# A gated product moved from VectorE to ScalarE and GpSimd, with another order in each chunk

### What does this kernel compute?

```python
xr, gate = jnp.split(x @ W_in.T, 2, axis=-1)
xr = xr + t_emb[:, None, :]
xc = jax.nn.silu(causal_depthwise_conv4(xr, W_conv) + b_conv)
xn = layernorm(xc) * ln_g + ln_b
Bm, Cm, dt = jnp.split(xn @ W_xproj.T, 3, axis=-1)
dt = jnp.tanh(dt @ W_dt.T + b_dt) * 0.01
Ad = 1.0 + dt * -jnp.tanh(A_log)
Bd = Bm * jnp.minimum(jnp.linalg.norm(xn, axis=-1, keepdims=True), 1.0)
def step(h, inputs):
    ad, bd, xt, ct = inputs
    h = jnp.clip(h * ad[:, :, None] + bd[:, :, None] * xt[:, None, :], -10.0, 10.0)
    return h, jnp.einsum('bd,bdh->bh', ct, h)
y = scan(step) + D * xn
return x + (y * jax.nn.silu(gate)) @ W_out.T
```

### What was edited?

ScalarE copies y from its PSUM bank into a new SBUF tile `ysb`, and GpSimd multiplies that with the gate. VectorE does so for the last chunk only, as before. On TensorE, in each chunk, both first taps of the convolution come ahead of the coefficients, `token_coef` ahead of `turn_back`, `turn_y` behind y group 0, `row_coef` ahead of taps 2 and 3, and `project_out` behind y group 1. ScalarE begins a chunk with the copy of y, and its other work is reordered as the diff shows.

```diff
--- before.py
+++ after.py
@@ -445,7 +447,7 @@
             def skip(i, k):
 
                 if from_chunk(i, k, 2):
-                    pe.wait_ge(s_ygs, num(i, k, 1, -1))
+                    pe.wait_ge(s_ys, num(i, k, 1, -1))
                 for m in range(MT):
                     mm = pe.matmul(py[k % 2][:, 128 * m:128 * m + 128], xnT[k % 2][:, m, :], ddiag[:, m, :],
                                    start=(m == 0), stop=False)
@@ -524,23 +526,21 @@
                 skip(i, k)
                 if c + 2 < NCH:
                     conv(i, k + 2, 0)
+                    conv(i, k + 2, 1)
+                if c + 1 < NCH:
+                    token_coef(i, k + 1)
+                    turn_back(i, k + 1, pv[0])
+                y_group(i, k, 0)
                 if c >= 1:
                     turn_y(i, k - 1)
                 if c + 1 < NCH:
-                    turn_back(i, k + 1, pv[0])
-                    token_coef(i, k + 1)
-                if c + 2 < NCH:
-                    conv(i, k + 2, 1)
-                y_group(i, k, 0)
+                    row_coef(i, k + 1)
                 if c + 2 < NCH:
                     conv(i, k + 2, 2)
+                    conv(i, k + 2, 3)
+                y_group(i, k, 1)
                 if c >= 1:
                     project_out(i, k - 1)
-                if c + 2 < NCH:
-                    conv(i, k + 2, 3)
-                if c + 1 < NCH:
-                    row_coef(i, k + 1)
-                y_group(i, k, 1)
                 gate(i, k, min(3, NCH - c))
                 if c == NCH - 1:
                     filler(pc, 2)
@@ -640,14 +640,6 @@
                     dve.wait_ge(s_yg, num(i, k, 4, s // 4 - 1))
                 dve.tensor_scalar(h[:, s % 8, half], pre[:, half], -CLIP, CLIP, ALU.max, ALU.min).then_inc(s_h[e], 1)
 
-            def gated(i, k):
-
-                dve.wait_ge(s_yg, num(i, k, 4, 4))
-                dve.wait_ge(s_sg, num(i, k, 1, 1))
-                if from_chunk(i, k, 1):
-                    dve.wait_ge(s_yt, num(i, k))
-                dve.tensor_tensor(yg[:, :], py[k % 2][:, :], sg[:, :], ALU.mult).then_inc(s_ygs, 1)
-
             def pair(i, fixed=None):
                 for k in range(2):
                     c = 4 if fixed is None else 2 * fixed + k
@@ -656,8 +648,6 @@
                             scan_pre(i, k, s, e)
                         for e in range(2):
                             scan_clip(i, k, s, e)
-                        if s == 2 and c >= 1:
-                            gated(i, k - 1)
 
 
             dve.memset(h[:, 7, :], 0.0).then_inc(s_zero, 1)
@@ -844,6 +834,12 @@
                     act.wait_ge(s_ygs, num(i, k))
                 act.activation(sg[:, :], pg[:, :], ACT.Silu).then_inc(s_sg, 1)
 
+            def y_out(i, k):
+                act.wait_ge(s_yg, num(i, k, 4, 4))
+                if from_chunk(i, k, 1):
+                    act.wait_ge(s_ygs, num(i, k))
+                act.activation(ysb[:, :], py[k % 2][:, :], ACT.Copy).then_inc(s_ys, 1)
+
             def y_by_channel(i, k):
                 act.wait_ge(s_yt, num(i, k, 1, 1))
                 if from_chunk(i, k, 1):
@@ -858,42 +854,39 @@
 
             def steps(i, k, c):
                 if c >= 1:
-                    scale_v(i, k, 5)
+                    y_out(i, k - 1)
+                scale_v(i, k, 5)
                 if c + 2 < NCH:
                     window(i, k + 2)
                 if c + 1 < NCH:
                     xn_by_channel(i, k + 1, pv[0])
-                if c >= 1:
-                    scale_v(i, k, 6)
-                    scale_v(i, k, 7)
+                scale_v(i, k, 6)
+                scale_v(i, k, 7)
+                scale_v(i, k, 8)
                 if c + 1 < NCH:
+                    spread_tokens(i, k + 1)
                     square(i, k + 1, pv[0])
-                scale_v(i, k, 8)
                 if c >= 1:
                     y_by_channel(i, k - 1)
-                if c + 1 < NCH:
-                    spread_tokens(i, k + 1)
                 scale_v(i, k, 9)
                 scale_v(i, k, 10)
+                if c + 1 < NCH:
+                    round_weights(i, k + 1)
+                    step_size(i, k + 1)
+                    xn_by_token(i, k + 1, pv[0])
                 scale_v(i, k, 11)
-                if c + 1 < NCH:
-                    xn_by_token(i, k + 1, pv[0])
                 scale_v(i, k, 12)
-                if c >= 1:
-                    output(i, k - 1)
-                scale_v(i, k, 13)
                 if c + 2 < NCH:
                     conv_silu(i, k + 2)
+                scale_v(i, k, 13)
                 scale_v(i, k, 14)
                 if c + 2 < NCH:
                     row_mean(i, k + 2)
+                    row_variance(i, k + 2)
+                if c >= 1:
+                    output(i, k - 1)
                 if c + 1 < NCH:
-                    step_size(i, k + 1)
                     row_coef_out(i, k + 1)
-                if c + 2 < NCH:
-                    row_variance(i, k + 2)
-                if c + 1 < NCH:
-                    round_weights(i, k + 1)
                 scale_v(i, k, 15)
                 gate_silu(i, k)
                 if c + 1 < NCH:
@@ -1000,7 +993,19 @@
                     pool.wait_ge(s_pre[1], read)
                 pool.tensor_scalar(ad[k % 2][:, :], th[:, :], acol[:, 0:1], 1.0, ALU.mult, ALU.add).then_inc(s_ad, 1)
 
+            def gated(i, k):
+
+                copied, gates, turned = ready_values(pool, num(i, k, 1, 1), num(i, k, 1, 1), num(i, k))
+                pool.wait_ge(*READY)
+                pool.wait_ge(s_ys, copied)
+                pool.wait_ge(s_sg, gates)
+                if from_chunk(i, k, 1):
+                    pool.wait_ge(s_yt, turned)
+                pool.tensor_tensor(yg[:, :], ysb[:, :], sg[:, :], ALU.mult).then_inc(s_ygs, 1)
+
             def roots(i, k, c):
+                if c >= 1:
+                    gated(i, k - 1)
                 if c + 1 < NCH:
                     cap_root(i, k + 1)
                     decay(i, k + 1)
```

More of the change, by code:

```diff
@@ L143, in build @@
         sg = sb("sg", [128, DI])
+        ysb = sb("ysb", [128, DI])
         yg = sb("yg", [128, DI])
@@ L211, in build @@
         s_dx = sem("s_dx")
+        s_ys = sem("s_ys")
         s_ygs = sem("s_ygs")
```

### Where does the old version spend its time?

How to read it: one execution, slowest core, us unless ns; L and a number is a source line. 1 busy time by engine, 2 the same in 40 slices (tenths; PEclk the granted TensorE clock), 3 DMA queues, 4 the chain that set the end, 5 groups by cost and what they waited for, 6 DMA issues and landing times.

```text
span 664.4 us, 16672 instructions
## 1 busy us (share of the span) xinstructions
PE 628.9 (95%) x4449; PEld 421.5 (63%) x4449; DVE 644.3 (97%) x2116; ACT 542.0 (82%) x1373; POOL 123.2 (19%) x197
## 2 busy tenths in 40 slices
PE   8999999999999999999999999999999999999867
PEld 6666676566667666667666667666666766666423
DVE  6699999999999999999999999999999999999995
ACT  4598988888988888888888888888898888888742
POOL 0122212212211212220221221221221121222000
PEclk9999999999999999999999999999999999999889
DMA  4378678876778877678887777887677987675880
GB/s 149 101 176 216 189 180 205 227 183 175 185 182 213 214 185 193 176 180 199 213 205 180 184 180 184 214 212 196 170 186 176 220 214 193 179 182 158 207 207 16
DMA packets 74089, 123.00 MB, mean 185 GB/s; under 512 B 8336, under 2 KB 20904, under 8 KB 74040
## 3 DMA queue, kind: packets, MB, share of 16 engines
q1 hardware_dynamic: 74048, 122.57, 73.1%
HBM read 109.92 MB, written 12.58 MB: 184 GB/s over the span
## 4 chain that ended last, share of the span: by engine, by line
DVE 80%; issue 8%; PE 5%; ACT 3%; DMA 2%; ACTq 0%; SPq 0%; DVEq 0%
DVE pre L633 52%; DVE h L641 25%; DVE yg L649 3%; ACT xv L839 2%; DMA xv<-xn_scratch 1%; PE pg L338 1%; PE py L559 1%; PE pc L348 1%; ACT zx L800 1%; DMA xn_scratch<-xn 1%; PE pc L364 1%; PE pv L442 0%; PE py L461 0%; PE pv L515 0%; PE pv L384 0%
## 5 line engine op out<-in xcount | busy, mean ns | idle before, releaser
L633 DVE SCALAR_TENSOR_TENSOR pre<-h,ad,xv 128x256 f32<-128x256 f32 x760 | 331.2, 475 | 0.2
L839 ACT ACTIVATE xv<-xv,bc 128x512 f32<-128x512 f32 x380 | 269.8, 749 | 23.9 <-DMA xv<-xn_scratch 23.7
L641 DVE TENSOR_SCALAR h<-pre 128x256 f32<-128x256 f32 x1024 | 248.6, 284 | 0.0
L461 PE MATMUL py<-h,cw 128*32 128x512 f32 x1024 | 137.2, 608 | 7.2 <-DVE h L641 7.2
L348 PEld LDWEIGHTS pc<-diag,xr 128*128 128x128 f32 x992 | 122.7, 192 | 26.9 <-issue 25.2
L348 PE MATMUL pc<-diag,xr 128*128 128x128 f32 x992 | 135.8, 280 | 0.1
L633 DVE SCALAR_TENSOR_TENSOR pre<-h,ad,pv 128x256 f32<-128x256 f32 x264 | 114.3, 473 | 2.8 <-PE pv L428 2.7
L338 PEld LDWEIGHTS pg<-xt,win 128*128 128x128 f32 x512 | 60.2, 193 | 24.5 <-issue 24.5
L1001 POOL TENSOR_SCALAR ad<-th,acol 128x16 f32<-128x16 f32 x32 | 34.0, 1061 | 206.5 <-ACT th L811 166.9
L338 PE MATMUL pg<-xt,win 128*128 128x128 f32 x512 | 65.9, 282 | 0.0
L473 PE MATMUL pg<-wgate,xtb 128*128 128x512 f32 x128 | 63.4, 618 | 0.0
(11 more groups left out here) (103 smaller groups left out, 720.3 us busy)
## 6 DMA issues: line engine op xcount, KB each, us to landing
xv<-xn_scratch SPq DMA_DIRECT2D x380, 256.0 KB, 4.9
xn_scratch<-xn SPq DMA_DIRECT2D x32, 256.0 KB, 2.0
xt<-in_xT SPq DMA_DIRECT2D x32, 128.0 KB, 4.6
xtb<-in_xT SPq DMA_DIRECT2D x32, 128.0 KB, 5.3
out<-fin SPq DMA_DIRECT2D x32, 128.0 KB, 4.9
win<-in_w_in SPq DMA_DIRECT2D x1, 512.0 KB, 3.9
wgate<-in_w_gate SPq DMA_DIRECT2D x1, 512.0 KB, 3.9
wout<-in_w_out SPq DMA_DIRECT2D x1, 512.0 KB, 4.8
```

Source lines behind the costliest of these rows:

```text
L461: mm = pe.matmul(py[k % 2][32 * q:32 * q + 32, :], c_of[:, 128 * r + 32 * q:128 * r + 32 * q + 32], h[:, (4 * r + q) % 8, :], start=False, ...
L633: dve.scalar_tensor_tensor(out=pre[:, half], in0=h[:, (s - 1) % 8, half], scalar=ad[k % 2][:, s:s + 1], in1=v[:, half], op0=ALU.mult, op1= ...
L641: dve.tensor_scalar(h[:, s % 8, half], pre[:, half], -CLIP, CLIP, ALU.max, ALU.min).then_inc(s_h[e], 1)
L839: act.activation(xv[j][:, n, :], xv[j][:, n, :], ACT.Copy, scale=bc[j][:, s:s + 1]).then_inc(s_v, 1)
```

### What were the times without the change?

| what | value |
|---|---|
| median of the runs | 665.8 us |
| profiled execution: own time / span | 666.14 us / 664.4 us |
| granted TensorE clock, mean | 0.995 |
| busy: PE / DVE / ACT / POOL | 628.9 (95%) / 644.3 (97%) / 542.0 (82%) / 123.2 us (19%) |
| chain that ended last: DVE / issue / PE / ACT | 80% / 8% / 5% / 3% |
| DVE gated product, 128x512 from PSUM and SBUF, x31 | 681 ns each |
| ACT window, three copies in the chunk at 301.97 us: first start to last end | 1.05 us (0.60, 0.41, 0.26) |
| PE waiting for the gated product before `turn_y` (x30) | 20.7 us in all |

### What was predicted before the run?

VectorE was taken to bound the kernel before, at 19.73 us a chunk; the change closes a ScalarE-TensorE ring of 8.3 + 11.7 = 20.0 us, thirty chunks adding 7 us. Predicted 673 us, range 656 to 683.

### Faster or slower?

New time over old: 1.0158, so slower.

| | before | after |
|---|---|---|
| median of the runs | 665.79 us | 676.46 us (673.58 to 677.59) |
| ratio | | 1.0158, 95% interval 1.0143 to 1.0172: slower |
| profiled execution: own time / span | 666.14 / 664.4 us | 677.59 / 675.8 us |
| busy: PE / DVE / ACT / POOL | 628.9 / 644.3 / 542.0 / 123.2 us | 635.5 / 641.7 / 549.0 / 150.6 us |
| mean granted TensorE clock | 0.995 | 0.987 |

The chain that ended last, from the page of after: VectorE's 80% has become TensorE's 82%, with ScalarE's window and its scaling of v among the rest.

The account below looks back on a forecast made before the run.

Parts of the forecast that it names:

- VectorE set the pace before: Kernel before the change: VectorE bounds it, a chunk lasting 19.73 us, the distance of two gated products.
- 31 products of 0.60 us: Gated products taken off VectorE in 31 chunks: 18.6 us less if VectorE went on setting the pace.
- 647 and 19.13: Kernel of about 647 us and chunk of 19.13 us, if VectorE still set the pace without the gated product.
- a ring of 20.0 us: Last y group to next, through ScalarE and TensorE: 8.3 + 11.7 us, 0.25 more than now; thirty chunks add 7 us.
- two terms: ScalarE's part from last y group's start through the spreading, about 8.3 us, and TensorE's work after it, 11.7 us.
- the sum: Y group 1.06, copy 0.60, window 1.05, xn 1.51, scalings 2.67, spreading 1.69: 8.6, about 8.3 less overlaps; plus TensorE's 11.7 us.
- TensorE's part: Row coefficients to the next last y group: 11.84 us before, some 0.15 of it waiting for VectorE.
- Where TensorE waits: At the row coefficients, which can form only after ScalarE spreads the tokens, about 8.3 us after the last y group starts.
- VectorE's gain: Time freed on VectorE by losing the gated product, 0.60 us a chunk, turns into waiting for the step products.
- VectorE's slack: VectorE's spare time should absorb what GpSimd's wide product disturbs; that product is wanted only after y group 0.
- 673: Predicted time of the changed kernel in us, range 656 to 683; slower by over 0.3% given 0.65.
- The strongest way to a faster kernel: ScalarE and TensorE overlap more in the ring than starts show: 19.3 us gives about 653 us; faster given 0.25.

### Why was the prediction right, and where it was not?

The main cause of the slower time: the copy of y heads ScalarE's list, waits there for the last y group of the chunk before, and holds back the window's copies, for which TensorE then waits. This closes a ring of 20.00 us a chunk where VectorE had needed 19.74. With the window's copies and the one scaling of v before them put ahead of the copy of y, and nothing else changed, the kernel took 662.2 us instead of 676.5. Of the 11.4 us between the two profiled spans, 7.0 lie in 27 chunks of this ring and 4.0 behind the end of the scan.

- That VectorE set the pace before, and that 31 products of 0.60 us could at best bring 18.6 us: borne out. With the window first, and GpSimd multiplying one column only, the kernel took 650.2 us and a chunk 19.08 us; 647 and 19.13 had been the figures for a scan left to itself. Some 3 us of the rest lie at the end, where VectorE waited 4.2 us for the last y group instead of 1.3.
- That ScalarE and TensorE form a ring of 20.0 us, 0.25 more than now, and 7 us in all: measured 20.00, 0.26 more, and 7.0 us over the 27 steady chunks. The kind of ring was right, but so close an agreement is partly luck, as two terms missed in opposite ways. From the start of the last y group to the end of the spreading the sum had 8.3 us, and the trace after the change has 8.15: ScalarE's neighbours overlap by 0.60 us in all (7.54 us of rows in the 6.94 from 308.27 to 315.21) and not by 0.3, and 0.15 us pass between the group's end and the copy, which the sum left out. From the 11.84 us of TensorE's part the sum took 0.15 off for a wait for VectorE, but TensorE's rows before show no idle time there, and after the change the part takes 11.85 us (315.25 to 327.10). Thirty chunks of 0.25 us also make 7.5 us, where the sum said 7.
- Where TensorE waits: forecast at the row coefficients, behind the spreading of the tokens. The trace shows the wait ahead of that, at tap 0 of the convolution, which needs the window's copies: 23.4 us in 29 waits. That step of the ring had been passed over, as only what ends at the row coefficients was summed. The row coefficients start 0.04 us after the tokens are spread, and TensorE does not idle there. So the arm that was summed has the length of the one that TensorE waited for, to 0.04 us; nothing in the sum said that it would.
- That VectorE's gain would turn into waiting for the step products: wrong. It went into clips held while GpSimd multiplies (0.98 us instead of 0.48 in one chunk, 0.91 in the next) and into the wait for the scaled v of step 9 (8.8 us in all).
- That VectorE's slack would absorb what GpSimd's product disturbs: borne out. With one column multiplied instead of 512 the kernel took 675.7 us, and the wait for step 9 rose from 8.8 to 21.4 us.
- The end was not in the sum, and that is most of the 3.5 us between 673 and 676.5. In the last chunk TensorE has little work ahead, the output projection stands behind y group 1 and the granted clock was 0.50 from 652 to 657 us; VectorE waits 5.6 us for the last y group instead of 1.3, and 4.0 us of the longer span lie behind the scan. With the new order but without the move, TensorE did the same last work at a clock of 1.00, and that wait was 2.7 us: so 1.4 us came with the order and 2.9 with the lower clock. The executions after the change fit this: one at a mean clock of 0.995 had a span of 671.8 us, the profiled one, at 0.987, 675.8 us.
- The strongest way to a faster kernel, more overlap in the ring than the starts show and 19.3 us a chunk, did not come. ScalarE's work did overlap 0.3 us more than the sum had, and the ring took 20.00 us all the same.

### What carries over to other kernels?

When work moves from a busy engine to an idler one, cost not only the new instruction but what stands behind it in the list: an instruction that must wait for another engine's last result holds back all that follows on its in-order engine, ready or not. Sum the ring from row to row, one result to the same result a chunk later, and compare it with the old pace; here that gave 20.0 against 19.73 before anything ran. Sum every arm of it, up to each place where the next engine can wait: the arm that TensorE waited for here, by way of the window, had not been summed. Then look for what is ready earlier and let it pass: moving four instructions into a 2.4 us idle time turned 1.6% slower into 0.5% faster.

### What did the runs show of the hardware?

GpSimd's multiply of 128x512 float32 took 1.27 us, 1.9 times VectorE's 0.68 us for the same size; where it started together with a clip (320.04 against 320.03), it took 1.61 us. The Trainium skill, "GPSIMD Engine Reference", section "4.1 Engine selection", puts two-input operations there at about twice VectorE's time; the trace agrees, with 1.27 to 0.68, though VectorE's product took one of its inputs from PSUM.

VectorE's clip, which reads and writes SBUF, was held while the multiply ran: the two clips of a step, which take 0.48 us elsewhere, took 0.98 and 0.79 us, and end 0.35 us after the multiply in both traces (309.64 + 0.98 = 310.62 against 309.00 + 1.27 = 310.27; 321.21 + 0.79 = 322.00 against 320.04 + 1.61 = 321.65). The update before it, from 308.85 in after, which takes one input from PSUM, ran through at 0.86 us beside the multiply. The Trainium skill, "SBUF — State Buffer", section "Who interferes with whom", says that when VectorE runs in a mode with two ports, the one of VectorE and GpSimd that issues first has the shared ports for its whole instruction and the other is blocked; for the wide multiply the trace agrees, with these 0.35 us, but in which mode the clip ran no run shows. GpSimd's small decay before the change is another matter: recorded from 315.90 for 1.05 us, it left the clips beside it, from 316.01, at 0.48 us.
